# Causal mask in layer 0: selects of GpSimd on the probabilities in place of TensorE's mask matmuls

## The edit

The mask matmuls of the units are dropped, and with them the table "mask_k". For each unit of "sa0", GpSimd waits for the exp, and sets the probabilities of later keys to zero by an affine select in place, on the first 128 queries of each head in the buffer; the product waits for the select instead of the exp. The maxima keep their mask matmuls. The gain and bias of batch 0 behind "sa0" move behind the last unit of "sa0", and ORDER is another string.

```diff
 ORDER = (
-    "RSSSRRSSSXSSSMMMMXMMMMMXMMXMYYUSUYMMMRUYYMMPMUMXUPMUPMMUMPMUXUPMMMUXXUMPMUPMMUNPMUXMUPMYUMMUYYPUMMUN"
+    "RSSSSRSXSSSMMMMRXSMMMXMXMMMSMYYUYURMMMUMPUMMMPMUYMMMUMUPMUMMPMUXXYPMMUYMNUMPRUMYMUPMPMUXUPMMUMUMXPMU"
...
-            kinds["L"] += [[("stats", n, b)], [("centre", n, b)], [("turn", n, b), ("gain", n, b)]]
+            kinds["L"] += [[("stats", n, b)], [("centre", n, b)], [("turn", n, b)] + ([("gain", n, b)] if (n, b) != ("sa0", 0) else [])]
...
-              ("sa0", B - 1, 3, TB - 1, 1, SA0_UNITS - 1): [("stack", "ca0", "k", u, c) for u in (2, 3) for c in range(DC)]}
+              ("sa0", B - 1, 3, TB - 1, 1, SA0_UNITS - 1): [("gain", "sa0", 0)] + [("stack", "ca0", "k", u, c) for u in (2, 3) for c in range(DC)]}
...
-        mask_k = sb("mask_k", [P, 2 * P], BF16)
...
-                        mm = pe.matmul(banks[e][:, i * w:(i + 1) * w], k, q, start=True, stop=not a.causal,
+                        mm = pe.matmul(banks[e][:, i * w:(i + 1) * w], k, q, start=True, stop=True,
                                        skip_group_check=i > 0)
-                    for m, ms in enumerate(masks(mask_k) if a.causal else ()):
-                        for e, (one, mask) in enumerate(ms):
-                            mm = pe.matmul(banks[e][:, i * w:i * w + P], one, mask, start=False, stop=(m == 1),
-                                           skip_group_check=i > 0)
...
-                pe.wait_ge(*b_free.when(("unit", SEGMENT[name], n0 + block - 1)))
+                if a.causal:
+                    pe.wait_ge(*pool_done.when(("masked", n0 + block - 1)))
+                else:
+                    pe.wait_ge(*b_free.when(("unit", SEGMENT[name], n0 + block - 1)))
...
-            for t in (ident, pick, mask_q, mask_k):
+            for t in (ident, pick, mask_q):
...
+            def no_later_keys(step):
+
+                _, name, b, g, kt, j, n = step
+                a = ATTENTIONS[name]
+                hs, w = len(a.heads_of(kt, j)), S - a.queries_from(kt)
+                pool.wait_ge(*b_free.when(("unit", SEGMENT[name], n)))
+                p = prob_bufs[n % RING][:, 0:hs * w].rearrange("p (h q) -> p h q", h=hs)[:, :, 0:P]
+                pool.affine_select(out=p, in_=p, compare_op=ALU.is_ge, fill=0.0, base=0,
+                                   pattern=[[0, hs], [1, P]], channel_multiplier=-1).then_inc(*pool_done.next(("masked", n)))
+
...
             for step in STEPS:
                 kind = step[0]
-                if kind == "stats":
+                if kind == "unit" and ATTENTIONS[step[1]].causal:
+                    no_later_keys(step)
+                elif kind == "stats":
                     power(*step[1:])
```

More of the change, by code:

```diff
@@ L189 @@
 ORDER = (
-    "RSSSRRSSSXSSSMMMMXMMMMMXMMXMYYUSUYMMMRUYYMMPMUMXUPMUPMMUMPMUXUPMMMUXXUMPMUPMMUNPMUXMUPMYUMMUYYPUMMUN"
[L191 to L195, removed]
+    "RSSSSRSXSSSMMMMRXSMMMXMXMMMSMYYUYURMMMUMPUMMMPMUYMMMUMUPMUMMPMUXXYPMMUYMNUMPRUMYMUPMPMUXUPMMUMUMXPMU"
+    "NMUPMMUPYXUPMUMMUMPUNPMPUMNMUMLUPMLLMLUMLMRLXXPUMLMMMPLUXLMPMMUMULNUPUMXUMMPMUPUMMPUXMXMMUPMUXMXUMMP"
+    "UXMUMPNUPMMUPMUXUMNPUMPUMPXUNXUMMPUXUMPMUMUMPUMUMPMUMUPMUMUMPUMMUPMULUMPUMMUPUMLUMMPULMMUPUMUMPMULUM"
+    "PUMLULPUXMMULMPXMULUNPUMLUMPUMUMPMUUMMPUMUMPUMMUPUNUMMPUMUMPMUXUMPMUMUMPUXUMMPULUMPUXUMPUMMUPUMUMPMU"
+    "MUMPUNMUPUXMUNPMUMUMPUMUMPUMMUPUMUMPUMMUPUMMUPULUMPMUUMPMUMUMPUMUMPUMMUPUMUMPUMMUPUMMUPUNMUPMUMUMPUM"
+    "MUPUMMUPUMUMPUMMUPUNMUPUUPULUPUNUPULUPUUPUUPULUPULUPUULPLULPNLLLLLLLLL"
 )
@@ L1691, in _ @@
             pool.wait_ge(*pool_done.now())
-            for t, op, fill, by in ((pick, ALU.not_equal, 1.0, 1), (mask_q, ALU.is_ge, NEG, 1), (mask_k, ALU.is_ge, NEG, -1)):
+            for t, op, fill, by in ((pick, ALU.not_equal, 1.0, 1), (mask_q, ALU.is_ge, NEG, 1)):
                 pool.affine_select(out=t[:, :], in_=t[:, :], compare_op=op, fill=fill, base=HALF * by,
```

## What the kernel has to compute

```python
def _attn(q_in, k_in, v_in, wq, bq, wk, bk, wv, bv, wo, bo, causal):
    Q = (q_in @ wq + bq).reshape(Bq, Sq, H, HD)
    Kp = (k_in @ wk + bk).reshape(Bq, Sk, H, HD)
    V = (v_in @ wv + bv).reshape(Bq, Sk, H, HD)
    scores = jnp.einsum('bqhd,bkhd->bhqk', Q, Kp) / jnp.sqrt(jnp.float32(HD))
    if causal:
        mask = jnp.tril(jnp.ones((Sq, Sk), bool))
        scores = jnp.where(mask, scores, -jnp.inf)
    a = jax.nn.softmax(scores, axis=-1)
    o = jnp.einsum('bhqk,bkhd->bqhd', a, V).reshape(Bq, Sq, Dm)
    return o @ wo + bo
x = _layernorm(x + _attn(x, x, x, sa_wq, ..., True), ln1_g, ln1_b)
x = _layernorm(x + _attn(x, encoder_output, encoder_output, ca_wq, ..., False), ln2_g, ln2_b)
x = _layernorm(x + _moe(x, router_w, router_b, e_w1, e_b1, e_w2, e_b2), ln3_g, ln3_b)
```

## Where the time went without the edit

| | us |
|---|---|
| median of 3 runs (lowest to highest) | 1077.32 (1076.93 to 1081.02) |
| the profiled execution: its own time | 1076.83 |
| its span in the trace | 1075.1 |
| TensorE busy (share of the span) | 948.8 (88%) |
| VectorE busy | 666.9 (62%) |
| ScalarE busy | 534.2 (50%) |
| GpSimd busy | 116.4 (11%) |

### One profiled run, no edit

One profiled execution on the slowest core, in us unless ns is written; L12 is line 12 of the kernel. 1 busy time (PEld: TensorE's weight loads), 2 busy tenths in 40 slices (PEclk: granted clock), 3 DMA queues, 4 the chain that ended last, 5 costly groups with the idle time before them and its releaser, 6 DMA issues. The chain is left out here.

```text
span 1075.1 us, 15268 instructions
## 1 busy us (share of the span) xinstructions
PE 948.8 (88%) x5718; PEld 615.0 (57%) x5718; DVE 666.9 (62%) x1025; ACT 534.2 (50%) x978; POOL 116.4 (11%) x94
## 2 busy tenths in 40 slices
PE   7999999999998747799999906899799899998997
PEld 4555544333333333699999903455478565544686
DVE  4667789888885254577667634564564277755733
ACT  3455446777778602687887604333343304334521
POOL 9000300020000205000000063000100300000200
PEclk9999999999999968799999957999899999999999
DMA  8435404010200018576766330030000640110001
GB/s 268 148 126 121 72 33 139 21 52 22 100 31 12 1 40 286 184 235 211 239 206 228 109 88 1 1 118 1 1 1 1 137 98 1 61 59 0 1 1 40
DMA packets 72489, 93.85 MB, mean 87 GB/s; under 512 B 17688, under 2 KB 52256, under 8 KB 72128
## 3 DMA queue, kind: packets, MB, share of 16 engines
q1 hardware_dynamic: 70240, 88.68, 26.8%
q0 software_dynamic: 1536, 4.20, 1.2%
q10 hardware_dynamic: 640, 0.00, 0.0%
HBM read 65.86 MB, written 17.30 MB: 77 GB/s over the span
## 5 line engine op out<-in xcount | busy, mean ns | idle before, releaser
L1087 DVE TENSOR_REDUCE negmax<-a_bank 128x2 f32<-128x1024 f32 (+2 forms) x240 | 260.9, 1114 | 40.0 <-PE a_bank L738 19.3
L1502 ACT ACTIVATE probs<-b_bank 128x512 f32<-128x512 f32 (+1 forms) x302 | 163.4, 589 | 126.7 <-PE b_bank L769 67.6
L805 PE MATMUL o_bank<-probs,vx 128*32 128x512 f32 (+2 forms) x636 | 123.8, 582 | 2.3 <-ACT probs L1502 2.3
L780 PE MATMUL b_bank<-arena_r 64*128 64x512 f32 (+3 forms) x384 | 85.5, 443 | 17.8 <-ACT probs L1502 11.5
L877 PE MATMUL b_bank<-parts_r,arena_r 128*128 128x256 f32 x720 | 89.0, 283 | 2.1 <-ACT probs L1560 1.4
L889 PE MATMUL a_bank<-arena_r 128*128 128x256 f32 x720 | 89.7, 285 | 0.0
L877 PEld LDWEIGHTS b_bank<-parts_r,arena_r 128*128 128x128 f32 x720 | 87.0, 191 | 2.9 <-ACT probs L1560 1.9
L889 PEld LDWEIGHTS a_bank<-arena_r 128*128 128x128 f32 x720 | 87.2, 192 | 0.0
L780 PEld LDWEIGHTS b_bank<-arena_r 64*128 64x128 f32 x384 | 37.6, 185 | 84.1 <-ACT probs L1502 49.2
L726 PE MATMUL a_bank<-arena_r 64*128 64x512 f32 (+3 forms) x384 | 82.0, 435 | 3.7 <-DVE negmax L1087 1.9
L1291 DVE TENSOR_TENSOR arena_r<-arena,arena_r 128x2048 fp32r<-128x2048 f32 x30 | 67.6, 2289 | 16.2 <-ACT arena_r L1551 16.2
(11 more groups left out here) (196 smaller groups left out, 1437.6 us busy)
## 6 DMA issues: line engine op xcount, KB each, us to landing
arena<-in_L_xattn_e_w SPq DMA_DIRECT2D x30, 1024.0 KB, 5.4
arena_r<-parts_r SPq DMA_DIRECT2D x42, 256.0 KB
arena_r<-scratch_kr SPq DMA_DIRECT2D x24, 256.0 KB, 10.5
scratch_kr<-parts_r SPq DMA_DIRECT2D x8, 512.0 KB
sent<-in_ctx SPq DMA_DIRECT2D x15, 256.0 KB, 3.1
oT<-sent SPq DMA_DIRECT2D x15, 256.0 KB, 4.1
arena_r<-scratch_k SPq DMA_DIRECT2D x12, 256.0 KB, 4.5
arena<-in_ctx SPq DMA_DIRECT2D x2, 1024.0 KB, 8.0
```

Of the source, the lines that this page charges most:

```text
L780: mm = pe.matmul(banks[e][:, i * w:(i + 1) * w], k, q, start=True, stop=not a.causal, skip_group_check=i > 0)
L805: mm = pe.matmul(o_bank[at:at + w, q0:S], v_head(a, v_tile(a, b, kt), g * a.G + j), p, start=(kt == 0), stop=(kt == a.KT - 1), tile_positi ...
L1087: dve.tensor_reduce(negmax[:, gi % 2, half, qt, j:j + a.per_job], scores, AX.X, ALU.max, negate=True).then_inc(*a_free.next(step))
L1502: act.activation(prob_bufs[n % ring][:, 0:w], b_slot(key)[:, 0:w], ACT.Exp, scale=a.scale)\
```

## Timing with the edit

Run time stayed within half a per cent, down by 0.47%.

The changed kernel takes 1074.09 us (median of 11 runs, 1070.87 to 1076.49); the kernel before, timed beside it, 1079.26 us (11 runs, 1075.55 to 1081.28). The ratio is 0.9953 with a 95% interval of 0.9939 to 0.9967: 0.33 to 0.61% faster, about 5.1 us. The forecast was 9.3 us from a base of 1077.32 us; the time lies within the stated range, the gain is little more than half of the forecast one (and less than half of the 11.3 us that lie between 1068 us and the base timed beside it).

A forecast was written before the change was run, and what follows sets the result against it. The prediction took TensorE to bound layer 0's causal attention. From 1077 us it subtracted 9 us for the removed mask matmuls, with nothing further for the order, giving 1068 us, range 1059 to 1077.

The forecast's parts named there:

- TensorE is the bound: In layer 0's causal attention TensorE limits the time: from 75 to 100 us it is busy 24.70 us of 25.
- 64 groups at 0.14 us, 9 us, and all of it leaves the end: Removing the units' 256 mask matmuls saves 9 us, taken between 0.09 us (pitch) and 0.28 us (busy union) a group.
- VectorE takes none of the saving before 100 us: In the causal attention VectorE, busy 17.08 us of 25, takes no saving before 100 us; behind 150 us it can.
- nothing further for the order: The new order of layer 0 was given no gain of its own beyond the 9 us.
- selects are hidden: 96 selects on GpSimd, about 31 us, spread over the 128 us attention; six buffers and the order hide most of the delay.
- The other outcome that was named: Selects queue on GpSimd behind batch 0's power and offset, products and exps stall a few us: 1080 us; slower 0.10.

## Afterwards

### Why the prediction had the way right and the size too large

**What made the kernel faster.** TensorE no longer runs the 256 mask matmuls of the units. With the matmuls put back into the changed kernel, selects and new order kept, the ratio to the kernel before went from 0.9953 to 1.0008: 5.9 us, all of the gain. The new order alone, with matmuls, gave 1.0016 (0.9998 to 1.0033), so no gain. In what follows, "the attention" is the stretch of a trace from the first score of the causal attention's maxima to the last eviction of its products.

**Step "TensorE is the bound": right.** From 75 to 100 us TensorE was busy 24.70 of 25 us before and 24.57 after. Issuing each mask matmul twice in the kernel before lengthened the attention by 5.22 us and the whole by 0.36% (3.9 us).

**Step "64 groups at 0.14 us, 9 us, and all of it leaves the end": this failed.** The term was too large, and it was carried whole to the end. The attention before and after (us; busy time and instructions of PE, PEld, DVE, ACT, POOL; granted clock; DMA share and GB/s):

```profile
22.95:168.29 145.34, 141.80 (x1300) 76.92 (x1300) 106.89 (x184) 70.31 (x140) 14.71 (x11) 1.00 0.37 105
...
```

```profile
24.02:162.77 138.75, 133.53 (x1043) 68.89 (x1043) 106.51 (x184) 68.88 (x139) 38.95 (x105) 1.00 0.36 104
...
```

TensorE's busy time fell by 8.27 us (141.80 to 133.53), which is 0.13 us a group and looks like the forecast. But 0.84 us of that comes with the new order alone (140.96 us with matmuls and new order), and the matmuls are the other 7.43 us, 0.12 us a group. TensorE's idle time in the stretch rose by 1.68 us (3.54 to 5.22), so that the attention got 6.59 us shorter: 0.10 us a group. Doubling the matmuls added 0.08 us a group.

So the price lay near the start-to-start distance of 0.09 us that was taken as the lower bound. The step up to 0.14 us was made towards the busy union of 0.28 us a group, and most of that union was overlap with neighbouring matmuls. The reading of one distance was no safe bound either: it is 0.10 us behind 36 of the groups and 0.22 us behind 25, and the doubled matmuls added 0.11 us to either.

The Trainium skill, page "TensorE: Matmul & The Clock Gate", gives in "Back-to-back issue gap" N/2.4 + 2.5 ns for an isolated matmul at the full clock, so 56 ns at 128 columns, and in "The mechanism" says that matmuls in different row groups overlap; an estimate from it is two times 56 ns for four matmuls on two row halves, 0.11 us a group and 7.2 us for 64. The trace agrees: doubled groups pushed the next matmul by 0.11 us, and the 256 matmuls took 7.43 us of busy time out of the kernel that had both masks. The same section of the Trainium skill puts a sustained stream of weight loads and matmuls at about 81 ns a matmul of 128 columns, by which the estimate would be 0.16 us a group and 10.4 us; the trace does not agree with that here.

**Step "VectorE takes none of the saving before 100 us": held in the changed kernel, not in the old order.** In the changed kernel the trace shows no wait of a matmul for VectorE's maxima from 37 to 100 us, and from there to the last eviction such waits are 1.0 us in 4. With the selects and the old order, TensorE's matmuls of the maxima wait for VectorE to clear the score banks from 37 us to the last eviction for 2.2 us in 7 waits (2 of them ahead of 100 us), and 0.4 us in one wait before. With VectorE relieved (maxima over half the keys) the selects in the old order shortened the attention by 5.51 us in place of 4.07. VectorE was busy only about 74% of the attention (106.89 of 145.34 us); an average left room, the single hand-over didn't. What makes TensorE 1.06 us more idle in the changed kernel than with the matmuls put back is open: its matmuls' waits for VectorE's maxima are 0.9 us with the matmuls and 1.0 us without.

**Step "nothing further for the order": half right.** The new order is worth nothing with the matmuls (145.11 us against 145.34 for the attention), and 2.52 us of the attention with selects (138.75 against 141.27). That is more than the 1.4 us that VectorE's maxima cost in the old order; where the rest comes from was not separated. In the whole time that share isn't resolved: 0.9953 against 0.9963, with intervals of about 0.0015 to either side.

**Step "selects are hidden": right.** They took 31.9 us where 31 was forecast, and with matmuls and selects together the attention took 145.12 us, with matmuls alone 145.11. In the changed kernel TensorE's loads waited 1.9 us for them. The other outcome that was named, in which selects queue on GpSimd behind work that waits for VectorE and the products stall, didn't come about: from 37 to 165 us GpSimd waited 4.5 us once for VectorE's statistics, in place of 85.6 us, and the end moved the other way.

**From 6.59 to 5.1 us.** In the traces the attention began 1.07 us later, the stretch up to layer 0's last eviction gave back 0.94 us, and the work from there to the routing was 1.68 us shorter: the first scatter to the experts came 6.26 us earlier. That 1.68 us goes with the granted clock: over all eight traces the work between layer 0's last eviction and the first scatter took 32.79 us at a granted clock of 0.74 (the changed kernel), 34.35 to 34.48 us at 0.70 (four traces, two with the selects and two without) and 35.38 to 35.41 us at 0.66 (three, one with the selects). Whether the new timing brings the higher clock wasn't tried. The later stages run the same instructions, and the profiled pair differs in them by its granted clock. The ratio of all runs, 5.1 us, agrees with the 6.26 us within its interval (3.6 to 6.6 us).

### What to carry to other kernels

Price short matmuls on a saturated TensorE by how far they push the start of the next matmul (0.11 us for four here), not by their busy time (0.28 us), and look at more than one place, since the distance from start to start also depends on what follows. Carry to the end only what the other engines can follow. An engine that is busy three quarters of a stretch can still be the next bound at single hand-overs; an order found for the old balance then gave away 2.52 us of the attention. Element-wise masking in place on an idle engine was close to free here, with a ring of six buffers between producer and consumer; what smaller rings would cost wasn't tried.

### What the runs showed of the hardware

At the start, the same four 512-column float32 projections took 1.98 us before and 3.68 us after, at granted clocks of 1.00 and 0.66 in the stretch from 15 to 20 us. PE's timeline, before and after:

```profile
16.34 1.98 PE L657 MATMUL a_bank<-xT,oT 128*128 128x512 f32 x4 [2.42 <-DVE parts_r L1056]
...
```

```profile
16.21 3.68 PE L656 MATMUL a_bank<-xT,oT 128*128 128x512 f32 x4 [2.09 <-DVE parts_r L1054]
...
```

The matmuls run at about half speed after, so the clock stood at the lower of its two levels (1.2 in place of 2.4 GHz) for most of them. TensorE had sat idle for 2.09 us ahead of them, and for 2.42 us in the kernel before, where it stayed at the higher level; idle time alone doesn't tell the two apart. The fall stands in the profiled executions of the changed kernel and of the selects in the old order (idle 2.26 us), and in none of the other six, two of which have the selects too. Whether the fall belongs to the selects or to the execution is open. It is worth about 1.7 us at the start of two of the eight traces, which is why the attention was counted from the first score of its maxima.
